# Layer 1's attention: projections from half-precision parts, the lesser part of the queries made by GpSimd, and a new order within a pair of heads

## What was changed

The weights of q, k and v and the layer's x are split into a rounded f16 part and an f16 remainder, which GpSimd puts in the place of the f32 data (two f16 halves in the space of one f32) during the experts. Each projection of queries, keys or values becomes three f16 matmuls that accumulate, instead of one of f32. The scale of the queries is put into their weights and positions. The lesser part of the queries moves from VectorE to GpSimd, and the halves of `q2s` and `kst2` swap partitions for that. The order of the calls within a pair is new on TensorE, VectorE, ScalarE and GpSimd.

```diff
@@ between the experts, ScalarE @@
+                if n == 21:
+                    act.wait_ge(w_lo_ready, 2 * GROUPS)
+                    q_columns = wt[:, col["qkv"]:col["qkv"] + NH1 * 3 * D].rearrange("p (h d) -> p h d", h=NH1)[:, :, 0:D]
+                    nc.scalar.mul(q_columns, q_columns, SCALE).then_inc(qkv_scaled, 1)
+                    act.wait_ge(qkv_scaled, 1)
+                    nc.scalar.copy(aside[:, 0, :], wt[:, col["qkv"]:col["qkv"] + NH1 * 3 * D]).then_inc(aside_hi, 1)
...
@@ GpSimd @@
+            def halves_home():
+
+                step = [0]
+                pool.wait_ge(aside_hi, 1)
+                chain(halves_step, nc.gpsimd.tensor_tensor(aside[:, 1, :], wt[:, col["qkv"]:col["qkv"] + NH1 * 3 * D], aside[:, 0, :],
+                                                           ALU.subtract), pool, step)
+                nc.gpsimd.tensor_copy(qkv_halves, aside).then_inc(halves_ready, 1)
+                pool.wait_ge(logits_psum, B)
+                for b in range(B):
+                    nc.gpsimd.tensor_copy(x_halves[b][:, 0, :], x_hi[:, b * S:(b + 1) * S])
+                    nc.gpsimd.tensor_copy(x_halves[b][:, 1, :], x_lo[:, b * S:(b + 1) * S]).then_inc(halves_ready, 1)
...
+            def lesser_queries(k, m, half):
+
+                j, cols = k % 2 * 2 + m, slice(half * BANK, (half + 1) * BANK)
+                pool.wait_ge(qk_hi, 4 * k + 2 * m + half + 1)
+                nc.gpsimd.tensor_tensor(q2s[j][0:D, cols], qkf[m][0:D, cols], qhis[j][0:D, cols], ALU.subtract).then_inc(q_lo_ready, 1)
...
             for k in range(PAIRS):
+                if k + 1 < PAIRS:
+                    lesser_queries(k + 1, 0, 0)
                 sum_step1(k, 0, 0)
...
                 sum_step1(k, 2, 1)
+                if k + 1 < PAIRS:
+                    lesser_queries(k + 1, 0, 1)
                 sum_step1(k, 3, 0)
...
                 sum_step1(k, 6, 0)
+                if k + 1 < PAIRS:
+                    lesser_queries(k + 1, 1, 0)
                 sum_step1(k, 6, 1)
...
                 sum_step1(k, 11, 1)
+                if k + 1 < PAIRS:
+                    lesser_queries(k + 1, 1, 1)
@@ ScalarE: leading @@
                 nc.scalar.copy(kst[D:P, j, cols], qkf[m][D:P, cols])
-                nc.scalar.copy(kst2[D:P, j, cols], qkf[m][D:P, cols])
-                nc.scalar.mul(qhis[j][0:D, cols], qkf[m][0:D, cols], SCALE)
-                nc.scalar.mul(qhis[j][D:P, cols], qkf[m][0:D, cols], SCALE).then_inc(qk_hi, 1)
+                nc.scalar.copy(kst2[0:D, j, cols], qkf[m][D:P, cols])
+                nc.scalar.copy(qhis[j][0:D, cols], qkf[m][0:D, cols])
+                nc.scalar.copy(qhis[j][D:P, cols], qkf[m][0:D, cols]).then_inc(qk_hi, 1)
@@ VectorE: rest @@
-                nc.vector.tensor_tensor(kst[0:D, j, cols], qkf[m][D:P, cols], kst[D:P, j, cols], ALU.subtract)
-                nc.vector.scalar_tensor_tensor(out=q2s[j][D:P, cols], in0=qkf[m][0:D, cols], scalar=SCALE,
-                                               in1=qhis[j][0:D, cols], op0=ALU.mult, op1=ALU.subtract).then_inc(qk_ready, 1)
+                nc.vector.tensor_tensor(kst[0:D, j, cols], qkf[m][D:P, cols], kst[D:P, j, cols], ALU.subtract).then_inc(qk_ready, 1)
@@ TensorE: project_values1 and project @@
-                nc.tensor.matmul(ps[:, bank, :], xnt[:, b, 1 + t * P:1 + (t + 1) * P], wv[:, :, 2 * D:3 * D], start=True,
-                                 stop=True).then_inc(v1_psum, 1)
+                pe.wait_ge(halves_ready, b + 2)
+                for i, (a, c) in enumerate(((0, 0), (1, 0), (0, 1))):
+                    wv = qkv_halves[:, c, :].rearrange("p (h d) -> p h d", h=NH1)[:, :, 2 * D:3 * D]
+                    last = nc.tensor.matmul(ps[:, bank, :], x_halves[b][:, a, t * P:(t + 1) * P], wv, start=(i == 0), stop=(i == 2))
+                last.then_inc(v1_psum, 1)
...
-                nc.tensor.matmul(ps[:, 7, :], wt[:, col["qkv"] + head * 3 * D:col["qkv"] + head * 3 * D + 2 * D],
-                                 xnt[:, k // 4, 1 + half * BANK:1 + (half + 1) * BANK], start=True,
-                                 stop=True).then_inc(qk_psum, 1)
+                for i, (c, a) in enumerate(((0, 0), (0, 1), (1, 0))):
+                    last = nc.tensor.matmul(ps[:, 7, :], qkv_halves[:, c, head * 3 * D:head * 3 * D + 2 * D],
+                                            x_halves[k // 4][:, a, half * BANK:(half + 1) * BANK], start=(i == 0), stop=(i == 2))
+                last.then_inc(qk_psum, 1)
@@ TensorE, the order within a pair (its first part) @@
                     turned_scores1(k, 0, 0)
                     turned_scores1(k, 0, 1)
+                if k:
+                    products1(k - 1, 11)
                 if k + 1 < PAIRS:
                     project(k + 1, 0, 0)
                 if k < PAIRS:
                     turned_scores1(k, 1, 0)
                     turned_scores1(k, 1, 1)
                     turned_scores1(k, 2, 0)
-                if k:
-                    products1(k - 1, 11)
+                    turned_scores1(k, 2, 1)
                 if k + 1 < PAIRS:
                     project(k + 1, 0, 1)
                 if k < PAIRS:
                     products1(k, 0)
                 if k + 1 < PAIRS:
                     project(k + 1, 1, 0)
+                if k < PAIRS:
+                    products1(k, 1)
+                if k + 1 < PAIRS:
+                    project(k + 1, 1, 1)
+                    scores1(k + 1, 0, 0)
                 if k and k % 4 == 0:
                     project_output1(k // 4 - 1, 1)
-                if k + 1 < PAIRS:
-                    project(k + 1, 1, 1)
-                    scores1(k + 1, 0, 0)
                 if k < PAIRS:
-                    turned_scores1(k, 2, 1)
                     turned_scores1(k, 3, 0)
-                    products1(k, 1)
                     turned_scores1(k, 3, 1)
...
```

More of the change, by code:

```diff
@@ L158, in gated_layers @@
             "x_hi_ready", "x_lo_ready", "w_hi_ready", "w_lo_ready", "mid_hi_ready", "mid_lo_ready")
-        up_psum, up_ready, down_psum, acc_ready, gate1_ready, pos_loaded, ones_ready, masks_ready = named(
-            "up_psum", "up_ready", "down_psum", "acc_ready", "gate1_ready", "pos_loaded", "ones_ready",
+        qkv_scaled, pos_scaled, q_lo_ready, aside_hi, halves_step, halves_ready, up_psum, up_ready, down_psum, acc_ready, gate1_ready, pos_loaded, ones_ready, masks_ready = named(
+            "qkv_scaled", "pos_scaled", "q_lo_ready", "aside_hi", "halves_step", "halves_ready", "up_psum", "up_ready", "down_psum", "acc_ready", "gate1_ready", "pos_loaded", "ones_ready",
             "masks_ready")
@@ L193, in gated_layers @@
         b2_blocks = [w[:, 0:4, :].rearrange("p a c -> p (a c)") for w in att_t]
+        qkv_halves = wt[:, col["qkv"]:col["qkv"] + NH1 * 3 * D].bitcast(F16).rearrange("p (a f) -> p a f", a=2)
+        x_halves = [xnt[:, b, 1:S + 1].bitcast(F16).rearrange("p (a t) -> p a t", a=2) for b in range(B)]
+        aside = flat1[:, 4 * S:4 * S + NH1 * 3 * D].bitcast(F16).rearrange("p (a f) -> p a f", a=2)
         share_t = [wt[:, (T + 4 + b) * P:(T + 5 + b) * P] for b in range(B)]
@@ L197, in gated_layers @@
         ASKED_AT = {60: (0, 0), 62: (0, 1), 64: (1, 0), 66: (1, 1)}
-        LEADING_AT = {65: (0, 0), 67: (0, 1), 69: (1, 0), 71: (1, 1)}
-        REST_AT = {67: (0, 0), 69: (0, 1), 71: (1, 0), 73: (1, 1)}
+        LEADING_AT = {66: (0, 0), 68: (0, 1), 70: (1, 0), 72: (1, 1)}
+        REST_AT = {68: (0, 0), 70: (0, 1), 72: (1, 0), 74: (1, 1)}
         SCORES_AT = {76: ((0, 0), (1, 0)), 80: ((0, 1), (1, 1)), 84: ((0, 2), (1, 2)), 88: ((0, 3), (1, 3)),
@@ L532, in _ @@
             smaller_x(3)
+            def halves_home():
[8 more added lines that the diff above has]
+                    nc.gpsimd.tensor_copy(x_halves[b][:, 1, :], x_lo[:, b * S:(b + 1) * S]).then_inc(halves_ready, 1)
+            halves_home()
             for i in range(2):
@@ L537, in _ @@
             for j in range(2):
-                nc.gpsimd.memset(q2s[j][0:D, :], 0.0)
+                nc.gpsimd.memset(q2s[j], 0.0)
             pool.wait_ge(share_ready, B)
-            nc.gpsimd.memset(q2s[2][0:D, :], 0.0)
+            nc.gpsimd.memset(q2s[2], 0.0)
             pool.wait_ge(b2_psum, NT // 4)
[L542 to L546, removed]
+            nc.gpsimd.memset(q2s[3], 0.0).then_inc(ones_ready, 1)
+            pool.wait_ge(ones_ready, 1)
+            def lesser_queries(k, m, half):
+                j, cols = k % 2 * 2 + m, slice(half * BANK, (half + 1) * BANK)
+                pool.wait_ge(qk_hi, 4 * k + 2 * m + half + 1)
+                nc.gpsimd.tensor_tensor(q2s[j][0:D, cols], qkf[m][0:D, cols], qhis[j][0:D, cols], ALU.subtract).then_inc(q_lo_ready, 1)
+            for m in range(2):
+                lesser_queries(0, m, 0)
+                lesser_queries(0, m, 1)
             pool.wait_ge(acc_ready, NT * E1)
@@ L809, in leading @@
                 act.wait_ge(qkf_ready, 4 * k + 2 * m + half + 1)
```

(86 more changed lines are left out.)

## What the kernel has to compute

```python
def _L1_attn_ref(x, Wqkv, Wo):              # x: (4, 1024, 128), Wqkv: (1536, 128), Wo: (128, 512)
    H = 8; D = 64
    B, T, _ = x.shape
    qkv = jnp.einsum('bte,fe->btf', x, Wqkv).reshape(B, T, H, 3 * D)
    q, k, v = jnp.split(qkv, 3, axis=-1)    # each then transposed to (B, H, T, D)
    pe = sinusoidal_pe(T, D, q.dtype)
    q = q + pe[None, None]
    k = k + pe[None, None]
    scores = jnp.einsum('bhtd,bhsd->bhts', q, k) / jnp.sqrt(D)
    scores = jnp.where(causal, scores, -jnp.inf)
    probs = jax.nn.softmax(scores, axis=-1)
    attn = jnp.einsum('bhts,bhsd->bhtd', probs, v)
    out = attn.transpose(0, 2, 1, 3).reshape(B, T, H * D)
    return jnp.einsum('btf,ef->bte', out, Wo)
# layer 1's ffn: every token through 16 experts (128 -> 256 -> 128), weighted by a top-4 router
```

## Baseline

| what | value |
|---|---|
| median of 3 runs | 2616.44 us (2616.2 to 2616.7) |
| profiled execution: its own time | 2623.95 us |
| profiled execution: span | 2622.1 us |
| mean granted TensorE clock | 0.988 |
| busy in the whole span: TensorE / VectorE / ScalarE / GpSimd | 93% / 84% / 70% / 59% |
| 1800 to 1900 us (between experts): TensorE / VectorE / ScalarE / GpSimd | 94.64 / 87.75 / 86.50 / 1.80 us of 100 |
| 2200 to 2300 us (attention pairs): TensorE / VectorE / ScalarE / GpSimd | 88.63 / 77.34 / 65.43 / 54.84 us of 100 |
| granted TensorE clock, 2200 to 2300 us | 1.00 |

### Its profile

How to read it: one execution, slowest core, us unless ns; L and a number is a source line. 1 busy time by engine, 2 the same in 40 slices (tenths; PEclk the granted TensorE clock), 3 DMA queues, 4 the chain that set the end, 5 groups by cost and what they waited for, 6 DMA issues and landing times.

```text
span 2622.1 us, 46063 instructions
## 1 busy us (share of the span) xinstructions
PE 2449.1 (93%) x15848; PEld 1075.7 (41%) x15848; DVE 2203.0 (84%) x2598; ACT 1826.0 (70%) x3648; POOL 1536.9 (59%) x1421
## 2 busy tenths in 40 slices
PE   6899999999999999999999998999998898899887
PEld 3333333333333333333333345666674343343433
DVE  5489999999999999999999987877997777777774
ACT  5576667766677766677766765878887666666663
POOL 1278887878887788877788873000003545545455
PEclk9999999999999999999999998999999999999999
DMA  4000000000000000000000011000000000000000
GB/s 101 0 1 1 1 1 1 1 1 1 1 1 1 1 1 1 1 1 1 1 1 1 1 33 34 2 9 1 1 2 1 1 3 8 1 9 1 9 1 9
DMA packets 29356, 16.43 MB, mean 6 GB/s; under 512 B 8649, under 2 KB 28233, under 8 KB 29129
## 3 DMA queue, kind: packets, MB, share of 16 engines
q1 hardware_dynamic: 29128, 13.49, 2.0%
HBM read 11.39 MB, written 2.10 MB: 5 GB/s over the span
## 4 chain that ended last, share of the span: by engine, by line
PE 69%; DVE 16%; ACT 8%; issue 6%; POOL 1%; DMA 0%; SPq 0%; DVEq 0%; ACTq 0%; POOLq 0%
PE ps L1641 15%; PE ps L1602 8%; PE ps L1603 6%; PE ps L1579 5%; DVE negm L1080 4%; PE ps L1972 4%; DVE big L1094 4%; PE ps L1618 2%; PE ps L1565 2%; PE ps L1704 2%; PE ps L1706 2%; PE ps L1705 2%; PE ps L1742 2%; PE ps L1683 2%; PE ps L1685 2%
## 5 line engine op out<-in xcount | busy, mean ns | idle before, releaser
L479 POOL TENSOR_TENSOR att_t<-att_t,big 128x512 f32<-128x512 f32 x640 | 825.5, 1290 | 81.5 <-ACT big L708 9.2
L708 ACT ACTIVATE big<-ps 128x512 f32<-128x512 f32 x1024 | 575.9, 595 | 320.9 <-PE ps L1603 315.9
L1080 DVE TENSOR_REDUCE negm<-ps 128x16 f32<-128x1024 f32 x512 | 616.8, 1205 | 75.3 <-PE ps L1580 74.7
L1094 DVE TENSOR_TENSOR big<-big,ps 128x1024 f32<-128x1024 f32 x512 | 608.4, 1210 | 4.2 <-PE ps L1628 3.8
L1641 PE MATMUL ps<-big 128*64 128x512 f32 x2048 | 525.4, 614 | 0.0
L1602 PE MATMUL ps<-qhi,kst 128*128 128x512 f16 x1024 | 394.0, 385 | 9.4 <-ACT big L708 8.5
L1603 PE MATMUL ps<-q,kst 128*128 128x512 f16 x1024 | 389.7, 381 | 0.0
L562 POOL TENSOR_TENSOR att_t<-att_t,vbd 128x512 f32<-128x512 f32 (+1 forms) x192 | 195.5, 1047 | 155.4 <-ACT vbd L939 155.3
L479 POOL TENSOR_TENSOR att_t<-big 128x512 f32<-128x512 f32 x128 | 162.1, 1266 | 186.4 <-PE ps L1618 133.1
L1322 DVE TENSOR_REDUCE negm<-ps 128x1 f32<-128x128 f32 (+7 forms) x256 | 189.3, 752 | 75.4 <-PE ps L1811 71.3
L1579 PE MATMUL ps<-kst,qhi 64*128 64x512 f16 x512 | 199.0, 389 | 27.6 <-DVE negm L1080 26.6
(11 more groups left out here) (253 smaller groups left out, 4623.1 us busy)
## 6 DMA issues: line engine op xcount, KB each, us to landing
x_sb<-in_L_attn_hidden_states SPq DMA_DIRECT2D x4, 512.0 KB, 5.0
big<-in_L_ffn_W SPq DMA_DIRECT2D x8, 256.0 KB, 2.9
big<-in_L_ffn_w SPq DMA_DIRECT2D x4, 512.0 KB, 6.4
big<-in_L_ffn_w SPq DMA_DIRECT2D x8, 256.0 KB, 6.4
out_x<-x_sb SPq DMA_DIRECT2D x4, 512.0 KB, 3.2
big<-in_L_attn_Wqkv SPq DMA_DIRECT2D x1, 768.0 KB, 7.8
big<-in_L_attn_w_q SPq DMA_DIRECT2D x1, 512.0 KB, 5.4
big<-in_L_attn_w_o SPq DMA_DIRECT2D x1, 512.0 KB, 6.5
```

What stands on the lines that cost most here:

```text
L479: last = nc.gpsimd.tensor_tensor(w, e[:, 0] if u == 1 else w, e[:, u], ALU.add)
L708: nc.scalar.activation(weights_of(h)[:, u, :], ps[:, 2 + u % 2, :], ACT.Exp).then_inc(e_ready, 1)
L1080: nc.vector.tensor_reduce(negm[h % 2][:, t, 0:16], s_ps.rearrange("p (u c r) -> p c u r", u=U, c=NCH), mybir.AxisListType.XY, ALU.max, neg ...
L1094: nc.vector.tensor_tensor(e, e, ps[:, 5, :].unsqueeze(1).to_broadcast([P, 2, BANK]), ALU.mult).then_inc(p_ready, 1)
```

## Measured

New time over old: 0.9965, so close to no change.

The changed kernel takes 2608.49 us (median of 8 runs, 2605.35 to 2611.85) against 2616.57 us before (8 runs, 2615.56 to 2618.67): a ratio of 0.9965, with a 95% interval of 0.9957 to 0.9974. It is faster, by 8 us; 34 us were forecast. Its profiled execution has a span of 2606.2 us against 2622.1 us.

The account below looks back on a forecast made before the run. The prediction took TensorE as closest to the bound in the attention. From 2616 us it took 26 us of matmul time and 8 us of waits, giving 2582 us, with 2562 to 2605 us for 8 times in 10.

Parts of the forecast that it names:

- the faster projections: Attention loop and between the experts: three f16 matmuls replace one f32, saving 0.27 us each, 96 times, 26 us on TensorE.
- the new order: Within each pair: with the shorter way to the scores, gives back about half a microsecond in each of 15 pairs, 8 us.
- the lesser queries: Ahead of the next pair's scores: VectorE loses four subtractions per pair, about one on the path; GpSimd gains four.
- the engine that sets the pace of the whole pair: In the attention: TensorE comes closest to being the bound, busy 88.63 of 100 us against 77.34 for VectorE.
- The strongest way to a slower kernel: GpSimd's subtractions ahead of its sums cost over 2.5 us per pair, ending near 2628 us; slower by over 0.2%: 0.08.
- the half microsecond of waits won in each pair: In each of 15 pairs: waits given back by the shorter way to the scores and the new order, 8 us in all.

## Looking back

### Why the prediction was right in direction and wrong in size

**The main cause.** The change took 8 us and not 34 us because two of its three parts were misjudged: the faster projections gave a quarter of what was counted, and the new order cost 14 us instead of gaining. By exchanging one part at a time, the half-precision projections alone took off 0.26% (6.8 us of 2616.5 us), the lesser queries on GpSimd (with the scale in the weights and the swapped partitions) took off a further 0.62% (16 us), down to a ratio of 0.9912, and the new order gave 0.53% back (14 us), up to 0.9965. The new order loses through TensorE's clock: it gathers the short waits of a pair of heads into one pause of 2.77 us, and around or behind it the granted clock was at its lower level for 3 to 6 us in all eleven pairs of the trace that have this pause. With the old order of calls the longest pause is 1.70 us, and four of eleven pairs had the low clock. With the pause of 2.77 us filled by eleven matmuls whose result nobody reads, and nothing else changed, the clock stayed at 1.00 in every pair and the kernel took 2598.3 us, a ratio of 0.9919, about that of the old order (0.9912).

**What bounds the kernel.** The prediction took TensorE as the engine that sets the pace of the whole pair, from 88.63 busy us of 100 against 77.34 for VectorE, and did not weigh ScalarE, at 65.43. These are averages over parts with different bounds, and this is the first step that failed. In the front third of a pair (the 12 us from one of its two inversions of sums to the turned score that waits for ScalarE's roundings), ScalarE was busy for 11.13 of 12.07 us and TensorE for 9.48 us. Twelve roundings of 0.61 to 0.63 us stand there in a row between two exponentials. The front took 12.0 us before and after the change, with the pause filled and with the old order; with three of the twelve copies left out it took 10.15 us, at the same busy time of TensorE.

**The matmul time.** Three f16 matmuls for one in f32 were priced at 0.27 us saved, times 96, 26 us. The price of one was about right: TensorE's busy time in the front, with its four projections, fell by 1.08 us, 0.27 us each. That all of it lies on the path was the step that failed. With the f16 projections as the only change, TensorE's busy time fell by 1.60 us in a pair and the pair by 0.54 us (38.16 to 37.62 us at full clock): the front kept 0.29 us of 1.13 us and the back 0.25 us of 0.47 us. The rest became waiting, with TensorE's pause ahead of the turned scores up from 0.99 to 1.51 us. Fifteen such pairs are 8 us by this one pair, and 6.5 us were measured. With f32 projections put back into the changed kernel it took 2615.99 us, a ratio of 0.999 against 0.9965: again 6.5 us, and again 0.30 us in the front (12.33 against 12.03 us). What the 12 projections between the experts gave was not measured apart.

The page "TensorE: Matmul & The Clock Gate" of the Trainium skill (section "Back-to-back issue gap") gives N / 2.4 + 2.5 ns for the gap of an isolated matmul at the full clock and N / 1.2 at half, 216 ns and 427 ns for 512 columns. The trace agrees, with 0.22 us and 0.43 us. The same section gives about 131 ns for a sustained stream; here eleven such matmuls in a row took 2.54 us, which is still 0.22 us from one to the next.

**The lesser queries.** The prediction had about one subtraction of a pair leave the path, and put that together with the new order at half a microsecond a pair, 8 us in all. The mechanism was right and the term too small. With the old order kept, moving the subtractions to GpSimd took a pair from 37.62 to 36.13 us, both at full clock, and the kernel down by 16 us. In the back of the pair VectorE's inversion had come behind such a subtraction of 1.67 us, and TensorE's projection of values had waited 1.06 us for it before the change (1.02 us with f16 projections alone); this wait was gone. In the new order the same move is worth less by itself: with the subtractions back on VectorE the kernel took 2636.11 us, 26 us more than changed, but a pair at full clock took 36.94 us against 36.54 us for the changed kernel with its pause filled. The greater part of the 26 us is the clock: the pause there was 3.53 us, and pairs of the same work with the low clock took 38.12 to 42.36 us.

The strongest way to a slower kernel, that GpSimd's waits for ScalarE would make the sums late, did not come about: giving the work back to VectorE made the time longer, and neither the front nor the back of the pair was longer with it on GpSimd.

GpSimd's new work did slow VectorE, which the prediction left out: the keys' subtraction rose from 687 to 1430 ns in one head of the pair, and was 762 ns on average in the other. "SBUF — State Buffer" of the Trainium skill (section "Who interferes with whom") states that a VectorE instruction with two inputs in SBUF contends with a GpSimd instruction that reads SBUF. The trace agrees: with the queries' subtractions taken from GpSimd again, the keys' took 687 ns. It cost nothing in the front, which took 12.02 us then and 12.03 us in the changed kernel.

**The new order.** The prediction counted it into the half microsecond of waits won in each pair. It is the step that failed with the wrong sign. The total of TensorE's waits in the front was the same in both orders, 3.65 us in five pieces (the longest 1.70 us) and 3.63 us in three (the longest 2.77 us). What differed was the clock behind the last of them: 1.00 with the old order in the pair compared, and 0.94 with the new one, where the back of the pair took 25.70 us and not 24.11 us. Filling the pause brought it to 24.51 us. So about 1.2 us of the 1.6 us is the clock, and 0.4 us stays with the order of the back itself, which was not tried apart.

**How often the clock fell.** Eleven pairs of each trace have a pause ahead of the turned scores; in the other three the matmuls of a finished batch's output stand in its place, and those three stood at 1.00 in every kernel.

| kernel | pause, us | pairs of eleven below 1.00 |
|---|---|---|
| changed, pause filled | 0.39 | 0 |
| before the change | 0.99 | 0 |
| before, with f16 projections alone | 1.51 | 2 |
| changed, three copies of a pair left out | 1.51 | 5 |
| changed, with the old order | 1.70 | 4 |
| changed, with f32 projections | 2.77 | 6 |
| changed | 2.77 | 11 |
| changed, lesser queries on VectorE | 3.53 | 9 |

What stays open is which pause brings the clock down. A longer pause goes with more falls, but it does not decide alone: 2.77 us was followed by six in one kernel and eleven in another, and each row is one execution. The fall came at once in some pairs and about a microsecond into the next work in others. Nor is its price the same everywhere: 1.44 us in a pair with the old order, but nothing with f16 projections alone on the kernel before, where a pair took 37.56 us with the low clock and 37.62 us without it. There TensorE's wait of 1.02 us in the back was gone when the clock was low.

### What to carry to other kernels

Cut a loop's period at its longest waits and read busy time for each part: an engine at 65% on average was at 92% in one third of the period here, and two thirds of what a faster engine saved in each pair turned into waiting. Where TensorE must wait for another engine, the same idle time was cheaper here in several short waits than gathered in one, so after a reordering look at the granted clock behind the longest pause. A part of a change that seems certain and one that seems harmless are both worth a run of their own: here the certain one gave a quarter of its price, and the harmless one cost most of the profit.

### What was not expected of the hardware

Idle time of the same total, 3.6 us in a front of 12 us, went with the lower clock in eleven of eleven pairs when 2.77 us of it stood together, and in four of eleven when the longest piece was 1.70 us. Matmuls that do nothing useful made the kernel faster, by 0.46% (2598.3 us, a ratio of 0.9919 against 0.9965).
